# First attention: value matmuls of 130 columns cut into pairs of 65 that add up in PSUM

### What does this kernel compute?

```python
wh = (x @ weight).reshape(n, NHEADS, OUT_FEATURES)
awh_i = (wh * linear_i).sum(axis=2)
awh_j = (wh * linear_j).sum(axis=2)
e = leaky_relu(awh_i[:, None, :] + awh_j[None, :, :], negative_slope=0.2)
e = e + ((1.0 - adj) * -1e10)[:, :, None]
a = softmax(e, axis=1)
out = einsum('ijh,jhf->ihf', a, wh)
x = layernorm(x + out)
# the second layer (scores q.k, the same mask, softmax, values, Wo) follows
```

### What does the change do?

Each matmul of 130 value columns becomes two of 65, high part and low part, with the same mask as weights and the same 65 columns of PSUM as target, so that the high and the low part are added there. The evacuation reads half as many columns. The remaining additions (positive to negative, numerator and denominator) move from GpSimd to VectorE, two quads behind the evacuation; GpSimd keeps its transfers and, in the last chunk, `add_own`. The buffer `part` and its semaphore are gone.

```diff
-        scaled = s.sb("scaled", [P, TC, 2, VG], F32)
-        part = s.sb("part", [P, TC, 2, F + 1], F32)
+        scaled = s.sb("scaled", [P, TC, 2, F + 1], F32)
...
             def evacuate(u):
                 c, h, b = u // H, u % H, u % 2
                 dve.wait_ge(multiplied, QUADS * (u + 1))
-                if u > 0:
-                    dve.wait_ge(parted, u)
-                nc.vector.tensor_tensor(scaled[:], acc[:, b, :, 0:2 * VG].rearrange("p q (z v) -> p q z v", z=2),
-                                        k.row_factors[:, c * TC:(c + 1) * TC, h, :].unsqueeze(3).to_broadcast([P, TC, 2, VG]),
+                nc.vector.tensor_tensor(scaled[:], acc[:, b, :, 0:VG].rearrange("p q (z v) -> p q z v", z=2),
+                                        k.row_factors[:, c * TC:(c + 1) * TC, h, :].unsqueeze(3).to_broadcast([P, TC, 2, F + 1]),
                                         ALU.mult).then_inc(evac, 1)
+
+            def join(u):
+
+                c, h, b = u // H, u % H, u % 2
+                dve.wait_ge(evac, u + 1)
+                if u >= 2:
+                    dve.wait_ge(num_out[b], 16 * (u // 2))
+                nc.vector.tensor_tensor(num[:, b], scaled[:, :, 0, 0:F], scaled[:, :, 1, 0:F], ALU.add).then_inc(num_ready, 1)
+                nc.vector.tensor_tensor(k.den[:, c * TC:(c + 1) * TC, h:h + 1], scaled[:, :, 0, F:F + 1], scaled[:, :, 1, F:F + 1],
+                                        ALU.add).then_inc(den_made, 1)
...
                 if j == 3 and u > 0:
                     evacuate(u - 1)
+                if j == 5 and u > 0:
+                    join(u - 1)
...
             evacuate(U - 1)
+            join(U - 1)
             own_norm()
...
                         for edges, lo, hi in ((pos, 0, VG), (neg, VG, 2 * VG)):
-                            mm = pe.matmul(acc[:, b, it, lo:hi], edges[:, n % RING, t, rows], k.vals[:, 4 * j + t, h, lo:hi],
-                                           start=j == 0 and t == 0 and lo == 0, stop=j == QUADS - 1 and t == 3, skip_group_check=True)
+                            to = acc[:, b, it, lo // 2:hi // 2]
+                            for at in (lo, lo + F + 1):
+                                mm = pe.matmul(to, edges[:, n % RING, t, rows], k.vals[:, 4 * j + t, h, at:at + F + 1],
+                                               start=j == 0 and t == 0 and at == 0, stop=j == QUADS - 1 and t == 3 and at == lo + F + 1,
+                                               skip_group_check=True)
...
-            def join(u):
-
-                c, h, b = u // H, u % H, u % 2
-                pool.wait_ge(evac, u + 1)
-                if u > 0:
-                    pool.wait_ge(den_made, u)
-                nc.gpsimd.tensor_tensor(part[:], scaled[:, :, :, 0:F + 1], scaled[:, :, :, F + 1:VG], ALU.add).then_inc(parted, 1)
-                pool.wait_ge(parted, u + 1)
-                if u >= 2:
-                    pool.wait_ge(num_out[b], 16 * (u // 2))
-                nc.gpsimd.tensor_tensor(num[:, b], part[:, :, 0, 0:F], part[:, :, 1, 0:F], ALU.add).then_inc(num_ready, 1)
-                nc.gpsimd.tensor_tensor(k.den[:, c * TC:(c + 1) * TC, h:h + 1], part[:, :, 0, F:F + 1], part[:, :, 1, F:F + 1],
-                                        ALU.add).then_inc(den_made, 1)
...
-                for h in range(H):
-                    join(c * H + h)
-                    if c == C - 1:
-                        add_own(h)
+                for h in range(H if c == C - 1 else 0):
+                    pool.wait_ge(den_made, c * H + h + 1)
+                    add_own(h)
```

More of the change, by code:

```diff
@@ L510, in gat @@
         act_stepped, own_stepped, pos_made, neg_made = (s.sem(n) for n in ("act_stepped", "own_stepped", "pos_made", "neg_made"))
-        evac, parted, den_made, num_ready, passed = (s.sem(n) for n in ("evac", "parted", "den_made", "num_ready", "passed"))
+        evac, den_made, num_ready, passed = (s.sem(n) for n in ("evac", "den_made", "num_ready", "passed"))
         passed_pool = s.sem("passed_pool")
```

### What does the profiler show before the change?

The page is one execution under the profiler, slowest core; times in us unless marked ns, Lnnn a source line. Parts: engine busy times, 40 slices in busy tenths (PEclk is TensorE's granted clock), DMA queues, the critical chain, the costliest instruction groups (busy, mean ns, idle before and its releaser), DMA issues. The chain is left out here.

```text
span 1759.3 us, 48863 instructions; the slowest of 8 cores (1742.5 to 1759.3 us)
## 1 busy us (share of the span) xinstructions
PE 1586.5 (90%) x20802; PEld 1258.1 (72%) x20802; DVE 1574.4 (89%) x2588; ACT 1327.7 (75%) x1992; POOL 439.3 (25%) x428
## 2 busy tenths in 40 slices
PE   5996999999999999999999999887899967999996
PEld 2342999999999999999999999883344423555554
DVE  3899999999999999999999999996777876889864
ACT  1355999999999998998999999762223217999995
POOL 3643211313212113112113111433343320010010
PEclk9998999999999999999999999997999977999999
DMA  7340711811813614516317213017999955443300
GB/s 239 33 31 1 65 29 29 77 29 23 75 29 41 66 29 44 54 29 59 48 29 63 34 29 77 20 41 148 210 176 193 209 136 142 96 101 77 69 2 25
DMA packets 140538, 127.69 MB, mean 73 GB/s; under 512 B 53080, under 2 KB 114144, under 8 KB 137888
## 3 DMA queue, kind: packets, MB, share of 16 engines
q1 hardware_dynamic: 96912, 101.48, 24.3%
q0 software_dynamic: 42240, 23.07, 17.7%
q10 hardware_dynamic: 1168, 0.02, 0.0%
HBM read 156.84 MB, written 28.52 MB: 105 GB/s over the span
## 5 line engine op out<-in xcount | busy, mean ns | idle before, releaser
L687 PE MATMUL g_acc<-l_vals,g_pos 128*128 128x130 f16 x8192 | 958.2, 218 | 67.1 <-DVE g_neg L617 65.9
L578 ACT ACTIVATE g_step<-l_arow,l_steep 128x512 fp8e5<-128x512 f32 x1484 | 924.8, 709 | 82.0 <-DVE g_pos L610 70.2
L687 PE MATMUL g_acc<-l_vals,g_neg 128*128 128x130 f16 x8192 | 957.5, 221 | 0.0
L687 PEld LDWEIGHTS g_acc<-l_vals,g_pos 128*128 128x128 fp8e4 x8192 | 802.9, 98 | 82.1 <-DVE g_neg L617 80.2
L687 PEld LDWEIGHTS g_acc<-l_vals,g_neg 128*128 128x128 fp8e4 x8192 | 784.0, 96 | 0.0
L597 DVE TENSOR_SCALAR g_step<-l_arow,l_a_j 128x512 fp8e5<-128x512 f32 x564 | 328.1, 589 | 0.3 <-PEq L133 0.3
L705 POOL TENSOR_TENSOR g_part<-g_scaled 128x520 f32<-128x520 f32 x64 | 95.1, 1486 | 768.4 <-DVE g_scaled L625 751.2
L617 DVE TENSOR_TENSOR g_neg<-g_pos,l_strip 128x512 uint32<-128x512 uint32 x256 | 190.8, 745 | 0.0
L617 DVE TENSOR_TENSOR g_neg<-g_pos,k_shared 128x512 uint32<-128x512 uint32 x256 | 187.4, 732 | 0.0
L610 DVE TENSOR_TENSOR g_pos<-g_step,l_strip 128x512 uint32<-128x512 uint32 x256 | 175.5, 686 | 0.0
L610 DVE TENSOR_TENSOR g_pos<-g_step,k_shared 128x512 uint32<-128x512 uint32 x256 | 173.7, 678 | 1.7 <-ACT g_step L578 1.4
(11 more groups left out here) (234 smaller groups left out, 1724.8 us busy)
## 6 DMA issues: line engine op xcount, KB each, us to landing
l_arow<-scr_a_i SPq DMA_DIRECT2D x64, 256.0 KB, 3.8
scr_v<-p_vv SPq DMA_DIRECT2D x8, 1032.0 KB, 11.0
m_v<-scr_v SPq DMA_DIRECT2D x8, 1032.0 KB, 10.7
k_shared<-adjT POOLq DMA_DIRECT2D x32, 256.0 KB, 17.6
l_strip<-adjT POOLq DMA_DIRECT2D x32, 256.0 KB, 23.9
scr_y<-g_num SPq DMA_DIRECT2D x64, 128.0 KB, 3.7
p_nums<-scr_y SPq DMA_DIRECT2D x7, 1024.0 KB, 14.4
p_xs<-x SPq DMA_DIRECT2D x7, 1024.0 KB, 18.4
```

The lines of the kernel that those rows point to most:

```text
L578: ins = nc.scalar.activation(step[:, n % RING, t, :], arow[:, b, :], ACT.Sigmoid, scale=STEEP, bias=k.steep[:, h, 4 * j + t:4 * j + t + 1] ...
L687: mm = pe.matmul(acc[:, b, it, lo:hi], edges[:, n % RING, t, rows], k.vals[:, 4 * j + t, h, lo:hi], start=j == 0 and t == 0 and lo == 0, s ...
```

### How fast was the old version?

| | before |
|---|---|
| time, median of 3 runs (lowest, highest) | 1768.46 us (1767.5, 1807.56) |
| span of the profiled execution, slowest core | 1759.3 us |
| spans of the 8 cores | 1742.5 to 1759.3 us |
| TensorE busy (matmuls) | 1586.5 us, 90% |
| weight loads busy | 1258.1 us, 72% |
| VectorE busy | 1574.4 us, 89% |
| ScalarE busy | 1327.7 us, 75% |
| GpSimd busy | 439.3 us, 25% |

### What did the forecast say?

VectorE bounds the first attention before, TensorE after: 15.9 to 16.4 us a unit against 15.55, over 64 units, adds 45 us to the kernel before, giving 1813 us, range 1758 to 1885 us.

### Faster or slower?

Change in run time: +6.9%.

The changed kernel takes 1890.25 us (median of 4 runs, 1888.45 to 1890.82) against 1767.98 us of the kernel before: a ratio of 1.069, 95% interval 1.068 to 1.071, or 122 us more. The forecast was 1813 us, at most 1885 us. In some executions, whatever the kernel, the cores of one die show a lower granted clock and take longer; the ratio and the times of the experiments leave these out.

What follows compares the result with a forecast made beforehand.

Steps and rivals of the forecast that it cites:

- VectorE set the pace before, and would be relieved: First attention: VectorE never idle; half-size evacuation and no GpSimd additions would cut its unit from 15.55 to about 14.1 us.
- TensorE then sets the pace, with a weight load for every matmul: First attention after the split: TensorE paces, loading the same weights twice per pair, 512 loads and matmuls in a unit.
- A matmul of 65 columns takes 31 to 32 ns: First attention, read from the second: with its own load, 31 to 32 ns each, so 15.9 to 16.4 us a unit.
- the 45 us forecast: First attention: added time over 64 units, 0.35 to 0.85 us each, 22 to 54 us in all, taken as 45 us.
- TensorE waiting for nothing: First attention: 512 matmuls take 15.9 to 16.4 us a unit with no TensorE waits.
- The other side (half of 130 columns' time, 1730 us): First attention: 65 columns cost 29.2 ns, a unit 14.95 us, kernel about 1730 us; chance of over 2% faster 0.07.

### Why was the prediction wrong?

Main cause of the 122 us: the split doubles TensorE's matmuls and weight loads without halving the time of one, and the doubled stream of instructions is not delivered in time while the strips of the adjacency matrix (2 MB each, one for each chunk of the work) are being transferred. The first step costs about 114 us, the second about 74 us, and the relief of VectorE gives back 57 us. These come from the first attention's length in four kernels (slowest core's profile):

| kernel | first attention | step |
|---|---|---|
| before | 1013.7 us | |
| changed, but one matmul of 130 columns | 956.8 us | -56.9 |
| changed, strips 3 to 8 not loaded | 1070.5 us | +113.7 |
| changed | 1144.3 us | +73.8 |

The steps add to 130.6 us; the spans differ by 129.0 us. The two kernels in the middle ran on a chip on which the kernel before took 8.4 us more than beside the changed kernel, so each step holds to within several us. The step of 113.7 us has two parts: twice 31.8 ns in place of 57.6 ns, 6 ns for each of 16384 pairs, is 100 us, and about 10 us are the one strip load that this kernel kept. So the longer pairs cost some 100 us and the late instructions some 85 us.

- **VectorE set the pace before, and would be relieved: right.** With the half-size evacuation, the additions on VectorE and the matmuls of 130 columns kept, the kernel took 1717.6 us against 1776.4 us. VectorE's unit was forecast at 14.1 us and was 14.4 us, which changed nothing. The evacuation fell from 1.16 to 0.61 us, and the quad behind it from 2.90 to 1.60 us once GpSimd no longer added.
- **TensorE then sets the pace, with a weight load for every matmul: right.** The profile of the changed kernel counts 16384 weight loads for each of the two masks, as many as matmuls, and VectorE waits 148.7 us for TensorE in 800 us.
- **A matmul of 65 columns takes 31 to 32 ns: right, at the upper edge.** 31.8 ns in quiet stretches, 16.3 us a unit of 512, where the forecast had 15.9 to 16.4. It was read from a mixed stream of 129 and 65 columns in the second attention; by its own terms (0.71 us for eight of each, 57 to 58 ns for the long ones) that gives 30.8 to 31.8 ns. Twice 31.8 ns is 63.6 ns, against 57.6 ns for 130 columns in one. Against the 15.55 us a unit of before, 16.3 us is 48 us in 64 units, close to the 45 us forecast. So this term of the sum, which already sets the relief of VectorE against the longer pairs, was right, and what is missing is the term below.
- **"TensorE waiting for nothing": this step failed.** The forecast took the quiet spacing for all 64 units and put nothing down for waits. With all but the first two strips left unloaded that holds: 31.99 ns, 1.7 us of issue idle time in 800 us, 1829.9 us in all. With all strips loaded, 56.7 us of issue idle time in the same 800 us and the lower clock behind it add 73.8 us. The forecast held the doubled instruction count in view only as weight loads of TensorE, not as bytes that must be fetched over DMA engines which the trace of the kernel before shows full behind a strip load (share 1.06 from 315 to 345 us).
- **The clock.** In the same 600 us (300 to 900) the granted clock was 1.00 before and 0.97 after. The drops come behind the pauses: soon after one of 3.7 us two matmuls took 0.11 us in place of 0.06 to 0.07 us. With strips 3 to 8 not loaded, the clock was 1.00 from 300 to 1100 us. So the lower clock comes with the pauses and adds to what they cost; it is no cause of its own.
- **The other side (half of 130 columns' time, 1730 us) did not come about.** A stream in which every second matmul had only 33 columns still needed 29 ns a matmul, so the 29.2 ns of that case are hardly more than what this stream needs with a quarter of the columns left out.

That the late thing is the fetch of instructions rests on four facts. The idle time has no releaser in the profile. It is gone at half the instruction rate with the same strip loads, and gone at the same rate without them. The instruction transfers of queue q8 grew from 163 to 291; the added 128 stand for 32768 added instructions (16384 matmuls and 16384 loads), 256 to a transfer. And the pauses end with these transfers: at full rate a transfer is needed about every 4.0 us, beside a strip they come up to 9.4 us apart, and each of the 23 pauses of over 1 us ended 1.1 to 1.6 us after one had landed. With the matmuls of 130 columns one is needed every 7.4 us, and distances of up to 10.5 us between them cause no idle time put to issue. The Trainium skill, "Runtime: NRT & Kernel Launch", section "Instruction fetch mechanics", states that instructions come in blocks of 16 KiB, 256 instructions, over a DMA queue of the sequencer's own: the trace agrees with the block size. It also calls the cost of crossing a block mostly hidden: that holds in this case's quiet stretches, and fails beside the strip transfers, with up to 3.8 us at a time. What delays the start of a transfer was not shown; once started, the one in the pause at 609 to 613 us took 0.95 us, as in quiet stretches.

Not shown either is what makes the floor near 29 ns, the weight load or the issue of two instructions; and why a stream of 65 columns alone runs at 31.8 ns, 3 ns above it. Sharing PSUM columns is not the reason: with the low part in columns of its own the spacing was 31.8 ns as well.

### What carries over to other kernels?

Splitting a matmul to let PSUM do an addition pays twice on TensorE: a weight load and a time that does not halve with the columns for each half (63.6 ns for two of 65 columns, 57.6 ns for one of 130), and twice the instructions to fetch. Before doubling the instructions of an engine, look for stretches where the DMA share is near 1: at one matmul and load per 57.6 ns this kernel lost nothing there, at one per 31.8 ns it lost 12 to 14 us for each 2 MB strip. And take a change apart before keeping or dropping it: here half of it, the shorter evacuation and GpSimd's additions gone, was worth 57 us by itself (in the run that showed this the low part of the values was left out of the sums, so the addition of it would have to be paid elsewhere).

### What was not expected of the hardware?

- Idle stretches of TensorE of up to 3.8 us, put to issue, while the DMA share was 0.88 to 1.17; transfers spread out to one 256 KB piece at a time still gave stretches of 3.1 us.
- Every second matmul cut from 65 to 33 columns brought the spacing from 31.8 only to 29 ns, where 32 columns less in each pair at 2.4 GHz would be 6.7 ns less on average.
- A quad of VectorE's work of 1.60 us took 2.90 us beside GpSimd's additions, and 1.60 us when these were gone. (The evacuation ahead of it was halved by the same change.)
